# Half of one stage's block products moved from the first pass over a matrix to the second

### What does this kernel compute?

```python
u, v = x, ...
for _ in range(3):
    v = mlp(adj @ u, uv weights)      # three layers, leaky relu
    u = mlp(adj @ v, vu weights)
x = layernorm(x + v)                  # the last u is not used: five products
x = layernorm(x + relu((inv_deg * A_prime @ x) @ W.T + b))   # A_prime from a*adj and the diagonal
x = layernorm(x + x @ W_self.T + (adj @ x) @ W_neigh.T + b)
h = relu(adj @ (f1 * (adj @ (x @ W1))))                      # two products
x = layernorm(x + adj @ (f2 * (adj @ (h @ W2))))             # two products
```

### What does the change do?

`region` and `add_regions` go, with their entries in the list of PSUM fills. `triangle` gets `left`: for chunk i of stage 1 (position p = 7 - i) the blocks c = 0 to i - 2, which are now loaded from `adjT` in the second pass and multiplied there by 512 columns, 21 in all, the ones of chunks 6 and 7 at the start of the pass. The first product of a sum overwrites `y_part` instead of adding to it; which one that is moves with the order.

```diff
@@ triangle
-    order = []
+    def left(p):
+        return [(s, p, c) for c in range(p + 2, CHUNKS)] if s == 1 else []
+
+    order = left(1) + left(0)
     if s == 1:
         order += [(1, 7 - 7, 1)]
-    order += ends(2, [1]) + ends(3, [1, 2])
+    order += left(2) + ends(2, [1]) + left(3) + ends(3, [1, 2]) + left(4)
...
     if s == 1:
-        order += ends(5, [0, 1])
+        order += left(5) + ends(5, [0, 1])
@@ first_sweep
-        for c in range(0, i - 1, REGIONS):
-            fills.append(("regions", t, range(c, min(c + REGIONS, i - 1))))
@@ lay_out
-        v.first = (v.s, v.i) not in touched and v.s > 1
+        v.first = (v.s, v.i) not in touched and (v.s > 1 or v.i == CHUNKS - 1)
@@ VectorE
-            def add_regions(n):
...
-                for r, c in enumerate(cs):
-                    src = gathered[n % 2][:, r * P:(r + 1) * P]
-                    if c == 0:
-                        nc.vector.tensor_scalar(to, src, x_undo[:, 1, c:c + 1], None, ALU.mult).then_inc(s_evict, 1)
-                    else:
-                        dve.wait_ge(s_evict, evictions(n) + r)
-                        nc.vector.scalar_tensor_tensor(to, src, x_undo[:, 1, c:c + 1], to,
-                                                       ALU.mult, ALU.add).then_inc(s_evict, 1)
...
-                add_whole(n, gathered[n % 2][:, :], 1, i, c, c == 0)
+                add_whole(n, gathered[n % 2][:, :], 1, i, c, c == max(i - 1, 0))
...
-                    for c in range(0, i - 1, REGIONS):
-                        cs = range(c, min(c + REGIONS, i - 1))
-                        if q == cs[-1] + 2:
-                            add_regions(FILLS.index(("regions", t, cs)))
@@ TensorE
-            def region(t, q):
...
-                src, r = piece(t, q), q - c0
-                for k in range(ROWS):
-                    last = add_up(1, ROWS * q + k, gathered[n % 2][:, r * P:(r + 1) * P], src[:, k, 0, :], src[:, k, 1, :],
-                                  k == 0, k == ROWS - 1)
...
-                    if q < i - 1:
-                        if (j, q) == (0, 0):
-                            pe.wait_ge(s_xtail, parts_made(1, i - 2))
-                        region(t, q)
```

More of the change, by code:

```diff
@@ L25 @@
 TURNED = 4
-REGIONS = 3
 ACCS = 5
@@ L443, in evictions @@
         def evictions(n):
-            whole = sum(len(f[2]) if f[0] == "regions" else 1 for f in FILLS[:n])
-            return whole + max(0, n - N0)
+            return n
         def x_of(s, i):
@@ L1036, in multiply @@
                 last.then_inc(s_mult, 1)
-            def region(t, q):
[L1040 to L1044, removed]
-                src, r = piece(t, q), q - c0
-                for k in range(ROWS):
-                    last = add_up(1, ROWS * q + k, gathered[n % 2][:, r * P:(r + 1) * P], src[:, k, 0, :], src[:, k, 1, :],
-                                  k == 0, k == ROWS - 1)
-                if q == min(c0 + REGIONS, i - 1) - 1:
-                    last.then_inc(s_fill, 1)
             def whole(s, c, where, to):
```

### Where does the old version spend its time?

How to read it: one execution, slowest core, us unless ns; L and a number is a source line. 1 busy time by engine, 2 the same in 40 slices (tenths; PEclk the granted TensorE clock), 3 DMA queues, 4 the chain that set the end, 5 groups by cost and what they waited for, 6 DMA issues and landing times.

```text
span 2149.1 us, 33759 instructions
## 1 busy us (share of the span) xinstructions
PE 2115.0 (98%) x13556; PEld 1193.2 (56%) x13556; DVE 1160.5 (54%) x2412; ACT 480.7 (22%) x874; POOL 47.6 (2%) x114
## 2 busy tenths in 40 slices
PE   6999999999999999999999999999999999999998
PEld 5889999944445444444444444554454444444444
DVE  7898888744335334433753764574353353343356
ACT  7988877511002101100210100010000000000000
POOL 0000000000000000000000000000000000000000
PEclk9999999999999999999999999999999999999999
DMA  9999999746653663665366356466637636746793
GB/s 353 385 367 340 334 309 301 260 194 219 240 210 118 244 249 142 211 246 201 139 244 250 114 216 252 162 219 258 242 118 269 262 135 225 266 170 231 257 368 129
DMA packets 114169, 507.58 MB, mean 236 GB/s; under 512 B 12768, under 2 KB 18272, under 8 KB 70112
## 3 DMA queue, kind: packets, MB, share of 16 engines
q1 hardware_dynamic: 112096, 499.14, 64.0%
q0 software_dynamic: 1920, 6.29, 0.9%
HBM read 434.08 MB, written 71.30 MB: 235 GB/s over the span
## 4 chain that ended last, share of the span: by engine, by line
PE 93%; DVE 4%; ACT 2%; issue 1%; POOL 0%; DVEq 0%; POOLq 0%; ACTq 0%
PE bank L1015 27%; PE bank L1016 27%; PE bank L1017 27%; PE bank L1026 4%; PE bank L1111 2%; PE bank L1089 2%; PE bank L1096 2%; PE bank L1144 1%; ACT ysum L563 1%; DVE blocks L733 0%; ACT blocks L595 0%; DVE y_part L773 0%; DVE blocks L739 0%; PE bank L1142 0%; PE bank L1140 0%
## 5 line engine op out<-in xcount | busy, mean ns | idle before, releaser
L1015 PE MATMUL bank<-blocks,x_parts 128*128 128x512 f16 (+1 forms) x3836 | 1182.0, 323 | 10.3 <-DVE blocks L739 7.7
L1016 PE MATMUL bank<-blocks,x_parts 128*128 128x512 f16 (+1 forms) x3836 | 1182.0, 323 | 0.0
L1017 PE MATMUL bank<-blocks,x_parts 128*128 128x512 f16 (+1 forms) x3836 | 1181.3, 323 | 0.0
L773 DVE SCALAR_TENSOR_TENSOR y_part<-bank,x_undo,y_part 128x512 f32<-128x512 f32 x545 | 408.4, 749 | 714.8 <-PE bank L1017 714.5
L1015 PEld LDWEIGHTS bank<-blocks,x_parts 128*128 128x128 f16 x3836 | 376.4, 98 | 303.7 <-issue 16.7
L1016 PEld LDWEIGHTS bank<-blocks,x_parts 128*128 128x128 f16 x3836 | 376.3, 98 | 298.2 <-issue 21.9
L1017 PEld LDWEIGHTS bank<-blocks,x_parts 128*128 128x128 f16 x3836 | 376.4, 98 | 292.2
L649 ACT ACTIVATE x_parts<-x_f,x_scale 128x512 f16<-128x512 f32 x80 | 57.8, 722 | 647.7 <-DVE x_scale L716 647.7
L739 DVE TENSOR_TENSOR blocks<-bank,blocks 128x512 f16<-128x512 f32 x256 | 172.1, 686 | 39.1 <-ACT blocks L595 37.1
L1026 PE MATMUL bank<-ident,blocks 128*128 128x128 f32 x1024 | 158.6, 279 | 15.2 <-DVE blocks L733 15.2
L595 ACT ACTIVATE blocks<-bank 128x512 f16<-128x512 f32 x256 | 149.9, 596 | 58.0 <-PE bank L1026 54.5
(11 more groups left out here) (86 smaller groups left out, 777.5 us busy)
## 6 DMA issues: line engine op xcount, KB each, us to landing
blocks<-adjT SPq DMA_DIRECT2D x343, 1024.0 KB, 4.8
blocks<-adj SPq DMA_DIRECT2D x128, 512.0 KB, 6.3
adjT<-blocks SPq DMA_DIRECT2D x256, 256.0 KB, 5.7
x_f<-x POOLq DMA_DIRECT2D x16, 256.0 KB, 5.2
x<-x_f POOLq DMA_DIRECT2D x8, 256.0 KB, 4.0
result<-x_f SPq DMA_DIRECT2D x8, 256.0 KB, 4.7
mat<-mats SPq DMA_DIRECT2D x1, 704.0 KB, 13.0
vec<-rowvecs SPq DMA_DIRECT2D x1, 256.0 KB, 5.9
```

The source lines that it names most:

```text
L773: nc.vector.scalar_tensor_tensor(y_part[:, i, :], src, x_undo[:, s % 2, c:c + 1], y_part[:, i, :], ALU.mult, ALU.add).then_inc(s_evict, 1)
L1015: nc.tensor.matmul(to, x_parts[:, s % 2, k, 0, :], head, start=start, stop=False)
L1016: nc.tensor.matmul(to, x_parts[:, s % 2, k, 0, :], tail, start=False, stop=False)
L1017: return nc.tensor.matmul(to, x_parts[:, s % 2, k, 1, :], head, start=False, stop=stop)
```

### How long did it take before?

| | |
|---|---|
| time, median of 3 runs | 2151.53 us (2151.18 to 2151.77) |
| profiled execution | 2150.93 us, span 2149.1 us |
| TensorE matmul (PE) | busy 2115.0 us, 98% of the span |
| VectorE (DVE) | busy 1160.5 us, 54% |
| ScalarE (ACT) | busy 480.7 us, 22% |
| DMA | 507.58 MB, mean 236 GB/s |
| loads of blocks from `adjT` | 343 of 1024 KB |

### What happened to the run time?

The kernel needs nearly the same time, 0.49% more.

| | before | after |
|---|---|---|
| time, median | 2151.53 us (5 runs) | 2161.70 us (5 runs, 2160.03 to 2163.22) |
| profiled execution, span | 2149.1 us | 2159.9 us |
| TensorE instructions (matmul) | 13556 | 12800 |
| DMA | 507.58 MB | 529.52 MB |

The ratio is 1.0049, 95% interval 1.0038 to 1.0060: 10.2 us slower. The prediction said 2162 us.

What follows compares the result with a forecast made beforehand. It took TensorE and, right below it, transfers to bound the first pass, and TensorE the second. 2151.5 - 45 (pieces gone) + 53.9 (new products) + 2 (waiting for loads) = 2162 us, range 2153 to 2173.

Steps and rivals of the forecast that it cites:

- The price of the new products: Second pass: 21 products of 12 matmuls by 512 columns at 213.7 ns add 53.9 us, all on the path.
- The 2 us of waiting for their loads: Second pass: each product loads its own 1 MB block, 2.7 us against 2.56 us of TensorE; 2 us of waiting added.
- The amount given back: First pass: the 84 pieces by 128 columns give back 46.6 us at 0.555 us each, taken as 45 us.
- a line through two points of the kernel before: First pass: chunk 2 at 48.0 us, chunks 3 to 6 at 53.55; 0.555 us a piece, 45.8 us without pieces.
- slack in the first pass: The columns streamed stay the same; only the first pass's slack, which hid a part of them, is lost.
- The reason given for where a chunk without pieces stops: First pass without pieces: the unchanged transfers stand right below TensorE; DMA share 1.02 in chunk 1.
- The strongest way to the other side: First pass held only by transfers, 389 GB/s, 43 us a chunk: about 59 us back, 2147 us; faster given 0.08.

### Why was the prediction right?

What decided it: the 21 new products by 512 columns cost the second pass their full TensorE time, 54.2 us by the run that left them out, and the 84 products by 128 columns that they replace (pieces, 12 matmuls each) gave back only 44.0 of the 56 us of TensorE that they took. Without pieces a chunk of the first pass (512 rows) takes 45.97 us, though TensorE's own work in it is 43.8 us: the pieces had stood in part in time in which TensorE otherwise waits, by the chain of the profile for ScalarE and VectorE. The difference, 10.2 us, is the slowdown.

- **The price of the new products was right.** 21 products of 12 matmuls at 213.7 ns, read from a stretch of the second pass where TensorE never stops, is 53.9 us. Without the products the changed kernel takes 2107.46 us, 54.2 us less.
- **The 2 us of waiting for their loads did not come.** The term rested on 385 GB/s, 2.7 us a block against 2.56 us of TensorE. No row stands beside that figure; the kernel before moves it from 54 to 107 us, in the first pass, where loads and stores run together. In the second pass, from 400 to 460 us, with loads alone, 422 GB/s are moved, so a block of 1.05 MB takes 2.48 us, and TensorE is busy 60 of 60 us. The Trainium skill's page "DMA: Bandwidth & Descriptors", section Bandwidth, gives 425 GB/s for 16 MB loaded by one core alone; the 422 GB/s of this trace agree.
- **The amount given back was near, 45 us said and 44.0 measured, and in part by luck.** The prediction drew a line through two points of the kernel before, 48.0 us for a chunk with four pieces and 53.55 us for chunks with 14 on average: 0.555 us a piece. The stretches that it timed begin and end some way into a chunk and have 5 and on average 14.5 pieces in them, by the place of their marks in the kernel and by the count of matmuls. With these counts the same line gives 0.584 us a piece, 49.1 us for 84 and a sum of 2158 us; and the 46.6 us of its own line became 45 with no reason given. Nor is the growth one line: chunks with 13, 16 and 20 pieces take 52.48, 54.49 and 57.16 us, 0.67 us a piece over 43.8 us, but without pieces a chunk stops at 45.97 us. What the prediction had right is that the change moves as many columns as before (1008 times 128 is 252 times 512), and that slack in the first pass, which hid a part of the pieces, is lost with them: at 0.67 us they would have given back 56 us. The sum came within 1 us because 1.0 us too much given back stood against 1.7 us of waiting that did not come.
- **The reason given for where a chunk without pieces stops was wrong.** The prediction had the transfers "right below" TensorE, by a DMA share of 1.02 in a chunk without pieces. With every second store cut to an eighth, 287 instead of 368 GB/s, a chunk takes the same 45.97 us and the kernel 2161.47 us. In the trace of the changed kernel no engine is seen to wait for a transfer from 120 to 345 us. The Trainium skill's page "Perfetto Trace Analysis", section Identifying the Most-Contended Engine, says that occupancy misleads for the 16 DMA engines; this run agrees, with a share that fell by a tenth only where the bytes per second fell by 22%.
- **What holds a chunk without pieces** is 43.8 us of TensorE and 2.15 us of waiting, at two handovers a chunk: a stretch in which the chain runs for 6.5 us through ScalarE and VectorE to the next tile's scaling, most of it hidden behind work that TensorE still has, and 0.9 us in which VectorE reads the finished sum of stage 0. That ScalarE's work is part of it is shown by a run: when ScalarE took the magnitudes of the rows from half of the columns only, a chunk took 45.11 us instead of 45.97 in the changed kernel, and 57.16 as ever in the kernel before with twenty pieces in it; the change then cost 6.6 us instead of 10.2. So 0.86 of the 2.15 us are shown to be ScalarE's, and 3.6 us of the 10.2. The second handover was read from the chain and not taken away by any run; that it makes most of the other 1.3 us is argued, not shown.
- **The strongest way to the other side failed at its premise.** It had chunks of 43 us, held by nothing but transfers. TensorE's own work in a chunk is 43.8 us, and the two handovers come on top.

### What carries over to other kernels?

Work that an engine does in a stretch where it also waits for others can be cheaper than the same work in a stretch where it never stops, as here, 44.0 against 54.2 us. Before moving it, find two things for the stretch that it leaves: the price of a unit where the engine is always busy (here 0.67 us a piece), and the time at which the stretch stops falling once the work is gone (45.97 us, not the 43.8 us of the engine's own work). A line drawn through both gives neither, and the units between two marks have to be counted, not taken from the name of the stage. A share of DMA engines at 1 says that transfers are in flight, not that they hold the stage; whether an engine waits for one is in the waits and in the chain. A right sum can stand on a wrong reason: the mechanism that the prediction named for that time, the transfers, would have misled the next step, since storing less gained nothing and cutting ScalarE's work gained 5.2 us.

### What did the runs show of the hardware?

Loads and stores together moved 368 GB/s at a DMA share of 1.02, with 44% of the stored bytes left out 287 GB/s at 0.92, and loads alone 422 GB/s at 1.01: in these three cases the share did not follow the bytes per second. A matmul by 128 columns with its own weight load took 56 ns in a run of twelve (12 in 0.67 us), against 53.4 ns for a quarter of one by 512 columns, so small matmuls as such lost only some 5% here.
